# Six chunks in place of five, chunk 0 spread over the partitions by TensorE, and gathers with a clear between them

## The diff under test

Chunk 1 becomes 16 rows and one more 16-row chunk stands next to last. For chunk 0, ScalarE's queue brings the gathered rows into SBUF as 39 partitions x 256 columns (x_nat); it is rounded into x_hi and a remainder x_lo, and TensorE multiplies both with 0/1 matrices (picks, a new input) that put each field on its partitions, in PSUM: one tile for x_self, seven for x_shift. Chunk 0 stores x_nat to DRAM once and loads only x_quad from there. The first gathers after chunk 0 have a memset of 256 columns between them, 11 are issued ahead where 19 were. The weights of layer 2 are loaded after x_shift of chunk 1, and are split during layer 0 of chunk 1. There are 5 warm-up matmuls where there were 10.

```diff
-ROWS = (16, 32, 32, 32, 16)
+ROWS = (16, 16, 32, 32, 16, 16)
-FIRST_PIECES, MID_PIECES = 2, 5
+FIRST_PIECES = 2
-SHIFT_ENDS = [(2, T0 - 1, T0) if c == 1 else (T0 - 1, T0) for c in range(CHUNKS)]
+SHIFT_ENDS = [(T0 - 1, T0)] * CHUNKS
+PICKS = 1 + T0
 JOBS = [
     [
-        "0N2 4N2 2N2 6N1",
-        "0N2 2Q2 4N2 6N1",
+        "0N2 2N2 4N2 6N1",
+        "0N2 2N2 4N2 6N1",
...
-        "0N2 2S2 8N2 18N2 12Q2 10Q2 14Q2 4N2 6S2 16Q2",
-        "4Q2 0N2 12S2 10Q2 2S2 14Q2 6N2 8Q2 16S2 18N2",
+        "0N2 2S2 8N2 12N2 18N2 10S2 4Q2 14Q2 6Q2 16Q2",
+        "4Q2 0N2 12S2 10Q2 2N2 14Q2 6N2 8Q2 16S2 18N2",
...
-WARM_UP = 10
-LATE_AT = 9
-GATHERS_AHEAD = 19
-GATHERS_FROM = 2
-GATHERS_EVERY = (0, 1, 1, 1, 1)
+WARM_UP = 5
+LATE2_AT = 1
+GATHERS_AHEAD = 11
+PACE = 256
+GATHERS_FROM = 0
+GATHERS_EVERY = (0, 1, 1, 1, 1, 1)
...
+            sp.dma_start(picks_in, picks).then_inc(picks_loaded, 16)
...
-            for m in range(GATHERS[0]):
-                sp.wait_ge(emb_first_in[m], 16)
-                store_gather(0, m)
-            for piece in pieces[FIRST_PIECES:MID_PIECES]:
+            sp.wait_ge(x_nat_in, 16 * GATHERS[0])
+            sp.dma_start(x_rows(0, 0, (1, F)), x_nat).then_inc(x_stored[0], 16)
+            for piece in pieces[FIRST_PIECES:W_PIECES]:
                 load_w(*piece)
-
             sp.wait_ge(x_stored[0], 16 * STORES[0])
-            load_self(0)
-            load_shift(0)
             load_quad(0)
-            gathered_to_dram(1)
-            for piece in pieces[MID_PIECES:]:
-                load_w(*piece)
             def fetch(c):
                 wait_products(sp, 0, c - 1)
                 sp.wait_ge(x_stored[c], 16 * STORES[c])
                 load_self(c)
                 load_shift(c)
+                if c == 1:
+                    for piece in pieces[W_PIECES:]:
+                        load_w(*piece)
...
             for c, m in gathers[:GATHERS_AHEAD]:
                 gather(c, m)
+                paces += 1
+                nc.gpsimd.memset(r2[:, 0:PACE], 0.0).then_inc(paced, 1)
+                pool.wait_ge(paced, paces)
...
+            def rows_in(m):
+                fields = min(FIELDS_AT_ONCE[0], F - m * FIELDS_AT_ONCE[0])
+                row0 = m * FIELDS_AT_ONCE[0]
+                act.wait_ge(emb_first_in[m], 16)
+                act.dma_start(x_nat[row0:row0 + fields, :].rearrange("f (b d) -> f b d", d=D),
+                              emb[0][0:fields * ROWS[0], m * D:(m + 1) * D]).then_inc(x_nat_in, 16)
...
+            def spread(bank, k0, n):
+                for i in range(n):
+                    to = bank[:, i * COLS[0]:(i + 1) * COLS[0]]
+                    nc.tensor.matmul(to, pick(k0 + i), x_hi, start=True, stop=False)
+                    mm = nc.tensor.matmul(to, pick(k0 + i), x_lo, start=False, stop=True)
+                return mm
+
+            pe.wait_ge(picks_made, 1)
+            pe.wait_ge(x_hi_made, 1)
+            pe.wait_ge(x_lo_made, 1)
+            spread(self_ps, 0, 1).then_inc(self_spread, 1)
+            for j, bank in zip(jobs[0][0], shift_banks):
+                last_spread = spread(bank, PICK_SHIFT + j.t0, j.n)
+            last_spread.then_inc(shift_made, 1)
             contract(jobs[0][0], 0)
```

More of the change, by code:

```diff
@@ L77 @@
 LEFT = 64
-SHIFT_ENDS = [(2, T0 - 1, T0) if c == 1 else (T0 - 1, T0) for c in range(CHUNKS)]
+SHIFT_ENDS = [(T0 - 1, T0)] * CHUNKS
 SELF_LOADS = 2
+PICKS = 1 + T0
+PICK_SHIFT = 1
 QUADS = 4
@@ L100 @@
     [
-        "0N2 4N2 2N2 6N1",
-        "0N2 2Q2 4N2 6N1",
+        "0N2 2N2 4N2 6N1",
+        "0N2 2N2 4N2 6N1",
         "0Q2 2N2 4N2 6N1",
         "2Q2 4S2 0Q2 6N1",
+        "0Q2 2Q2 4N2 6N1",
         "4Q2 0Q2 2S2 6N1",
@@ L212, in spans, with cin_tower @@
     return list(zip((0,) + ends[:-1], ends))
-def cin_tower(nc, first_ids, ids, table, dense_t, w_top1, one_row, w_top2, b_top2, w_top3,
+def cin_tower(nc, first_ids, ids, picks, table, dense_t, w_top1, one_row, w_top2, b_top2, w_top3,
               w0a, w0b, w1, w2, biases, out):
@@ L264, in cin_tower @@
             n_split += n
[L266 to L269, removed]
+        split0 = [tiles for tiles in split_tiles if tiles[0] == 0]
+        split1a = [(layer, t0, n) for layer, t0, n in split_tiles if layer == 1 and t0 < FIRST_PIECES * W_PIECE]
+        split1b = [(layer, t0, n) for layer, t0, n in split_tiles if layer == 1 and t0 >= FIRST_PIECES * W_PIECE]
+        split2 = [tiles for tiles in split_tiles if tiles[0] == 2]
         W_AT = (0, T0, T0 + T1)
@@ L291, in cin_tower, with pick @@
         bt2_row = x_self[0:1, 2 * B:2 * B + M2]
+        assert PICKS * P + COLS[0] <= T0 * CH
+        picks_in = x_shift[0:F, 0:PICKS * P]
+        x_nat = x_shift[0:F, PICKS * P:PICKS * P + COLS[0]]
+        spare = [z_hi[PSPLIT][i][0:F].rearrange("p t n -> p (t n)") for i in (4, 3)]
+        assert PICKS == 2 * CH // P and 2 * COLS[0] <= CH
+        x_hi, x_lo = spare[1][:, 0:COLS[0]], spare[1][:, COLS[0]:2 * COLS[0]]
+        def pick(k):
+            return spare[0][:, k * P:(k + 1) * P]
         ps = [pb("ps_layer0"), pb("ps_layer1"), pb("ps_layer2")]
@@ L298, in cin_tower @@
         last_bank2 = ps[0][:, 0:COLS[LAST]]
+        shift_banks = [ps[1], ps[2], h[0], h[1]]
+        assert [(j.t0, j.n, j.kind) for j in jobs[0][0]] == [(0, 2, NAT), (2, 2, NAT), (4, 2, NAT), (6, 1, NAT)]
         assert 2 * COLS[LAST] <= CH
@@ L313, in cin_tower @@
         emb_in = [sem(f"emb_in{c}") for c in range(CHUNKS)]
+        x_nat_in = sem("x_nat_in")
+        picks_loaded = sem("picks_loaded")
+        picks_made = sem("picks_made")
+        x_hi_made = sem("x_hi_made")
+        x_lo_made = sem("x_lo_made")
+        self_spread = sem("self_spread")
+        shift_made = sem("shift_made")
         x_stored = [sem(f"x_stored{c}") for c in range(CHUNKS)]
         x_self_in = sem("x_self_in")
-        x_shift_in = [[sem(f"x_shift{c}_in{g}") for g in range(len(SHIFT_ENDS[c]))] for c in range(CHUNKS)]
+        x_shift_in = [[sem(f"x_shift{c}_in{g}") for g in range(len(SHIFT_ENDS[c]))] if c else None
+                      for c in range(CHUNKS)]
         x_quad_in = [sem(f"x_quad{c}_in") for c in range(CHUNKS)]
         self_made = sem("self_made")
+        paced = sem("paced")
         biases_in = sem("biases_in")
@@ L340, in cin_tower @@
         ps_read = [ps0_read, r01_made, r2_made]
-        STORES = [GATHERS[0] if c == 0 else 3 for c in range(CHUNKS)]
+        STORES = [1 if c == 0 else 3 for c in range(CHUNKS)]
         TOP_LOADS = 8
@@ L412, in rows_of_gathers @@
                 return bass.AP(x_dram[c].tensor, row0 * COLS[c], [[D, parts], *dims, [1, D]])
[L414 to L424, removed]
             def store_gathers(c):
@@ L511, in _ @@
             for c in range(1, CHUNKS):
-                if c > 1:
-                    gathered_to_dram(c)
+                gathered_to_dram(c)
                 fetch(c)
@@ L554, in _ @@
             gathers = [(c, m) for c in range(1, CHUNKS) for m in range(GATHERS[c])]
+            paces = 0
             for c, m in gathers[:GATHERS_AHEAD]:
                 gather(c, m)
+                paces += 1
+                nc.gpsimd.memset(r2[:, 0:PACE], 0.0).then_inc(paced, 1)
+                pool.wait_ge(paced, paces)
             gathers = gathers[GATHERS_AHEAD:]
@@ L587, in split_hi, with round_picks, round_x, copy_self0 @@
                 nc.scalar.activation(part(z_hi, j, c), z_of(j, c), ACT.Copy).then_inc(hi_made[j.kind], 1)
+            def rows_in(m):
[4 more added lines that the diff above has]
+                              emb[0][0:fields * ROWS[0], m * D:(m + 1) * D]).then_inc(x_nat_in, 16)
+            def round_picks():
+                act.wait_ge(picks_loaded, 16)
+                nc.scalar.activation(spare[0][:, 0:PICKS * P], picks_in, ACT.Copy).then_inc(picks_made, 1)
+            def round_x():
+                act.wait_ge(x_nat_in, 16 * GATHERS[0])
+                nc.scalar.activation(x_hi, x_nat, ACT.Copy).then_inc(x_hi_made, 1)
+            def copy_self0():
+                act.wait_ge(self_spread, 1)
+                nc.scalar.activation(x_self[:, 0:COLS[0]], self_ps[:, 0:COLS[0]], ACT.Copy).then_inc(self_made, 1)
             def copy_self(c):
-                act.wait_ge(x_self_in, SELF_LOADS * 16 * (c + 1))
+                act.wait_ge(x_self_in, SELF_LOADS * 16 * c)
                 nc.scalar.activation(self_ps[:, 0:COLS[c]], x_self[:, 0:COLS[c]], ACT.Copy).then_inc(self_made, 1)
@@ L637, in splits @@
                 return [j for j in jobs[layer][c] if j.split]
-            round_w(split_early)
+            round_w(split0)
+            round_picks()
+            for m in range(GATHERS[0]):
+                rows_in(m)
+            round_x()
+            copy_self0()
+            round_w(split1a)
+            round_w(split1b)
             act.wait_ge(biases_in, 16)
-            copy_self(0)
-            round_w(split_late)
             relu_h(0, 0)
+            split_hi(splits(1, 0)[0], 0)
             relu_h_turned(0, 0)
```

(43 more changed lines are left out.)

## The program it belongs to

```python
e = jnp.stack([tbl_0[ids[:, 0]], ..., tbl_38[ids[:, 38]]], axis=1)     # (1024, 39, 16)
h = x = e
for i, (W, b) in enumerate(zip(Ws, bs)):                             # three layers, L = 128
    Wr = W.reshape(F0, h.shape[1], L)
    z = jnp.einsum('bfd,bgd->bfgd', x, h)                              # products of all pairs
    cur = jax.nn.relu(jnp.einsum('bfgd,fgl->bld', z, Wr) + b[None, :, None])
    h, direct = (cur[:, :64], cur[:, 64:]) if i != 2 else (h, cur)
    outs.append(direct)
z = jnp.concatenate(outs, axis=1).sum(-1)                              # (1024, 256)
h = jnp.concatenate([z, dense_ctx], axis=1)
h = jnp.maximum(h @ W_top1 + b_top1, 0.0)
h = jnp.maximum(h @ W_top2 + b_top2, 0.0)
y = h @ W_top3
```

## The kernel as it stood

| | before |
|---|---|
| time, median of 3 runs | 202.85 us (202.05 to 206.07) |
| profiled execution: time, span of its slowest core | 204.06 us, 202.3 us |
| spans of the eight cores | 191.7 to 202.3 us |
| TensorE matmul busy | 168.6 us (83%) |
| GpSimd busy | 148.6 us (73%) |
| VectorE busy | 144.5 us (71%) |
| ScalarE busy | 118.8 us (59%) |
| DMA | 24.08 MB, 119 GB/s over the span |

### One profiled run, no edit

One profiled execution on the slowest core, in us unless ns is written; L12 is line 12 of the kernel. 1 busy time (PEld: TensorE's weight loads), 2 busy tenths in 40 slices (PEclk: granted clock), 3 DMA queues, 4 the chain that ended last, 5 costly groups with the idle time before them and its releaser, 6 DMA issues.

```text
span 202.3 us, 2110 instructions; the slowest of 8 cores (191.7 to 202.3 us)
## 1 busy us (share of the span) xinstructions
PE 168.6 (83%) x690; PEld 117.9 (58%) x690; DVE 144.5 (71%) x169; ACT 118.8 (59%) x178; POOL 148.6 (73%) x99
## 2 busy tenths in 40 slices
PE   0199127886099999759999999999999989999995
PEld 0044025773057966434566686676658846987994
DVE  0243031994395899197999799899999596999710
ACT  2133202681197776075868947997967698599411
POOL 3877775084089999455979999399799747998910
PEclk9999957699759999967999999999999999999999
DMA  4859997879997099998469998154900330000000
GB/s 68 258 80 177 193 187 85 235 214 176 225 194 102 4 197 179 169 202 160 42 134 193 203 209 167 25 124 92 221 18 0 105 115 0 2 0 3 0 0 0
DMA packets 17374, 24.08 MB, mean 119 GB/s; under 512 B 11686, under 2 KB 13502, under 8 KB 16372
## 3 DMA queue, kind: packets, MB, share of 16 engines
q1 hardware_dynamic: 16083, 23.61, 55.8%
q0 software_dynamic: 1280, 0.33, 3.1%
HBM read 23.35 MB, written 0.58 MB: 118 GB/s over the span
## 4 chain that ended last, share of the span: by engine, by line
PE 56%; DMA 23%; SPq 8%; issue 5%; ACT 4%; DVE 3%; POOL 1%; DVEq 0%; ACTq 0%
PE ps_layer L853 50%; DMA x_shift<-x_rows 11%; DMA x_quad<-x_rows 6%; DMA emb<-table,table_rows 3%; SPq L465 2%; DMA x_rows<-emb 2%; SPq L455 2%; ACT z_hiQ L587 2%; PE ps_layer L868 1%; PE ps_layer L870 1%; ACT h_turned L612 1%; DVE z_pool L749 1%; DVE z_nat L749 1%; SPq L456 1%; DMA ids_first<-first_ids 1%
## 5 line engine op out<-in xcount | busy, mean ns | idle before, releaser
L542 POOL TENSOR_TENSOR z_loQ<-z_pool,z_hiQ 128x1024 fp32r<-128x1024 f32 (+1 forms) x53 | 108.4, 2075 | 32.7 <-ACT z_hiQ L587 32.3
L587 ACT ACTIVATE z_hiQ<-z_pool 128x1024 fp32r<-128x1024 f32 (+1 forms) x53 | 48.6, 927 | 32.6 <-DVE z_pool L749 31.2
L853 PE MATMUL ps_layer<-z_nat,w_all 128*128 128x512 f32 (+2 forms) x142 | 58.0, 540 | 9.9 <-DVE z_nat L749 9.9
L853 PE MATMUL ps_layer<-z_hiQ,w_hi 128*128 128x512 f32 (+1 forms) x112 | 42.0, 387 | 11.3 <-ACT z_hiQ L587 11.3
L534 POOL DMA_INDIRECT emb<-table,table_rows x40 | 39.2, 981 | 9.0 <-issue 7.8
L853 PEld LDWEIGHTS ps_layer<-z_nat,w_all 128*128 128x128 f32 (+1 forms) x142 | 29.1, 213 | 26.1 <-issue 14.0
L853 PE MATMUL ps_layer<-z_hiQ,w_lo 128*128 128x512 f32 (+1 forms) x112 | 38.7, 357 | 0.0
L853 PE MATMUL ps_layer<-z_loQ,w_hi 128*128 128x512 f32 (+1 forms) x112 | 33.1, 395 | 0.1
L853 PEld LDWEIGHTS ps_layer<-z_hiQ,w_hi 128*128 128x128 f32 x112 | 21.6, 193 | 18.3 <-ACT z_hiQ L587 10.7
L853 PEld LDWEIGHTS ps_layer<-z_loQ,w_hi 128*128 128x128 f32 x112 | 19.5, 189 | 7.4 <-issue 4.5
L853 PEld LDWEIGHTS ps_layer<-z_hiQ,w_lo 128*128 128x128 f32 x112 | 21.8, 194 | 3.6 <-issue 1.0
(11 more groups left out here) (57 smaller groups left out, 170.4 us busy)
## 6 DMA issues: line engine op xcount, KB each, us to landing
x_quad<-x_rows SPq DMA_DIRECT2D x6, 640.0 KB, 17.4
x_quad<-x_rows SPq DMA_DIRECT2D x6, 576.0 KB, 17.4
w_all<-w SPq DMA_DIRECT2D x8, 320.0 KB, 6.0
x_shift<-x_rows SPq DMA_DIRECT2D x4, 468.0 KB
x_shift<-x_rows SPq DMA_DIRECT2D x2, 936.0 KB
x_quad<-x_rows SPq DMA_DIRECT2D x4, 320.0 KB, 7.6
x_quad<-x_rows SPq DMA_DIRECT2D x4, 288.0 KB, 6.9
emb<-table,table_rows POOLq DMA_INDIRECT x40, 5.9
```

Source lines behind the costliest of these rows:

```text
L542: nc.gpsimd.tensor_tensor(part(z_lo, j, c), z_of(j, c), part(z_hi, j, c).bitcast(F32), ALU.subtract).then_inc(lo_made[PSPLIT], 1)
L587: nc.scalar.activation(part(z_hi, j, c), z_of(j, c), ACT.Copy).then_inc(hi_made[j.kind], 1)
L853: mm = nc.tensor.matmul(bank, w[0:rows, at + t, :], z[:, t, :], start=first and n == 0, stop=last and n == len(tiles) - 1)
```

## Timing with the edit

Slower: a run takes 6.3% more time than it did.

| | before | after |
|---|---|---|
| time, median | 202.45 us (4 runs) | 214.93 us (4 runs) |
| ratio after to before | | 1.0633, interval 1.0556 to 1.0711 |
| spans of the eight cores | 191.7 to 202.3 us | 206.0 to 213.3 us |
| TensorE matmul busy, slowest core | 168.6 us | 173.2 us |
| GpSimd busy, slowest core | 148.6 us | 157.6 us |

The forecast was 186 us, faster; the change makes the kernel 6% slower.

What follows compares the result with a forecast made beforehand. The prediction took the start to set the time, with TensorE the bound once fed. It summed 65 + 106 + 10 + 4 to 185 to 186 us and predicted 186 us, range 178 to 196.

Steps and rivals of the forecast that it cites:

- TensorE bounds once it is fed, and the start starves: Kernel before: one 32-row chunk takes 34.0 us with only TensorE on the chain; ahead of that TensorE waits for transfers.
- Chunk 0's products at 19 us, its layer 1 at 29, chunk 1's x_shift at 38: Start: gathers landed by 12.0 us, then hop, rounding, 16 short matmuls; layer 1 at 29 instead of 35; chunk 1's gathers first.
- Chunk 2's layer 0 near 60 us: After chunk 1's x_shift: transfers bind, about 4.4 MB at 206 GB/s with some gaps, bringing this layer near 60 us.
- Its side-by-side matmul 5 us later, near 65: Chunk 2: its side-by-side matmul comes near 65 us, after its layer 0 near 60.
- What remains then is 106.3 + 10 + 2 to 4 us, about 120: From chunk 2's matmul: 106.3 us as before from 95.97, about 10 for 16 rows more, 2 to 4 fixed costs.
- 7 us of loss: Kernel before, from chunk 1's side-by-side matmul at 61.15 us: next one 34.8 us later despite a 16-row layer 2; some 7 lost.
- The fixed costs of smaller chunks: Smaller chunks cost a further 2 to 4 us in fixed costs of ScalarE and VectorE.
- The gathers cost GpSimd little, as it waits there anyway: GpSimd: the paced gathers cost it little; no term for them in the sum.
- The other side: Chunk 2's x_shift only at 80 us, VectorE later behind TensorE with halved chunks; ends at 205 us; chance of slower 0.04.

Runs made afterwards that it cites:

- both edits: Kernel after with 15 gathers ahead in place of 11 and the split of layer 2's weights behind the products of chunk 1's layer 0: 208.4 us.

## Review

### Why the prediction was wrong

**The main cause.** The change issues 11 gathers ahead of GpSimd's first subtraction (the step that makes the low part of a product tile) where the kernel before issued 19, and puts each of the rest behind one subtraction. In the stage from chunk 2's side-by-side matmul to chunk 3's, GpSimd then alternates a subtraction of 2.4 us and a gather of 0.95 us and sets the pace. With 15 ahead in place of 11, and nothing else changed, this stage fell from 35.8 to 31.4 us (mean of the cores), the mean span of the cores from 209.3 to 202.7 us, and the kernel from 214.9 to 206.2 and 210.4 us. It also works on five chunks: with 15 ahead such a stage took 36.2 us and with 19 ahead 34.0, as in the kernel before. These 6.6 us are the larger half of the 12.8 us by which the mean span of the cores grew.

The sizes fit. In the slowest core seven gathers stand on the chain of that stage, 0.96 us each with 0.16 us of gap, 7.8 us together. With 15 ahead three are left; four fewer should give 4.5 us, and the stage shortened by 4.4.

**The second cause.** A chunk of 32 rows near the end became two of 16. From chunk 3's side-by-side matmul to the end, less the work of the 16 rows by which the two kernels differ there, it takes 77.1 us in place of 72.2; with five chunks put back it took 72.2 again. Some 2 us of the difference are TensorE's own (in the slowest cores it is busy for 88.5 less 17.0 us, against 69.3 before). The rest is its idle time, above all in the last stage (two layers 2 and one layer 1 of the last chunks): 5.0 us of 36.0, where it had been idle for 2.5 of 39.9. Somewhat over 1 us of the loss is left over ahead of chunk 3.

**Point by point**, for the slowest core, where the forecast's 65 + 120 us became 83.5 + 129.8:

- *TensorE bounds once it is fed, and the start starves.* Right for the kernel before. But from it the forecast took that every microsecond won at the start reaches the end. It doesn't: with five chunks, the spread, and 19 gathers ahead, layer 1 of chunk 0 started some 9 us earlier, and the kernel took 202.5 us in its one time (before: 200.1 to 204.6), with a median core of 197.7 us against 195.2. The next wait, x_shift of chunk 1, ended no earlier, and chunk 1's side-by-side matmul came 3.5 us later in the mean. What holds it there was not separated.
- *Chunk 0's products at 19 us, its layer 1 at 29, chunk 1's x_shift at 38.* Right within 2 us: 19.35, 28.4 and 39.6 us.
- *Chunk 2's layer 0 near 60 us.* The step that failed first, and the largest part of the miss: x_shift of chunk 2 came at 73.0 us. The forecast counted only bytes over a rate, 4.4 MB at 206 GB/s, and a few microseconds of gaps. From 38 to 73 us the core moved 5.4 MB, since x_quad of chunk 2 was issued right behind x_shift and shared the queues; at 206 GB/s that would be 26 us, and most of the other 9 are the stretch from 48 to 58 us, in which the queues moved 39 GB/s (an estimate from these rates). In it SyncE waited for the last gather of chunk 2, issued at 44.1 behind four subtractions and landed at 52.2, and then for a store; the load behind them took 14.5 us. Taking the gathers out of it brought x_shift only 1.8 us in the mean, and with the products of chunk 1 also made in one go 2.5 us (mean of four cores). What held the rest was not isolated; the trace with both edits has the stores of chunk 2's rows, issued from 38.7 us, behind the weights of layer 2 and x_quad of chunk 1 in the same queues, and the loads that need them start at 52.4.
- *Its side-by-side matmul 5 us later, near 65.* It took 10.5 us, to 83.5. Seven of the 27 tiles of a 32-row chunk, at the 34.0 us that TensorE takes for all, are already 8.8 us (an estimate).
- *What remains then is 106.3 + 10 + 2 to 4 us, about 120.* It was 129.8 us. The forecast had itself read 7 us of loss in the stage of before that starts at 61 us, and then let the same stage of the new kernel run at TensorE's full rate, about 28 us (34.0 less 16 rows of layer 2). It took 35.8. The fixed costs of smaller chunks were mis-sized: 4.9 us in the tail alone, where 2 to 4 were put down, and they were laid to ScalarE and VectorE, while nearly half is TensorE's own time.
- *The gathers cost GpSimd little, as it waits there anyway.* Wrong, and the largest single cause of the loss against the kernel before. It stood in the sum at nothing, and in the slowest core the stage lost about 8 us to it. GpSimd was busy for 32.9 of the 35.8 us of that stage, which a share of 73% over the whole span hides.
- *The other side.* It named four gathers behind the subtractions and x_shift of chunk 2 at 80 us, and ended at 205 us, with a chance of 0.04. The four gathers were there, and with x_shift already at 73 us the kernel was even slower than that, since the gathers' cost to the subtractions was not in it.

The Trainium skill, in "Perfetto Trace Analysis", section "DMA Instruction — SWDGE (GPSIMD)", says that the end shown for a DMA that GpSimd issues is when its descriptors are written, not when the data has moved. The trace agrees: the gather at 44.08 us is shown with 0.96 us, and what waits for it goes on 8.1 us later.

### What to carry to other kernels

An engine that issues transfers between pieces of its own work pays for them in the stage where that work sets the pace; read its busy time by stage, and issue what is left while it still waits for its first piece. Time won at the very start is worth only what the next wait lets through: before building it, look up what that wait ends on (here the gathers and transfers of chunk 1), and whether the change brings that one forward too. When a forecast divides bytes by a rate, look up when the queues will have work at all: 10 us at 39 GB/s were most of the lateness of x_shift here. Cutting a chunk near the end to let something start sooner has a price of its own, 4.9 us here, that can be read from the stages behind the start.

### What the runs showed that was not expected

- Where gathers follow one another without a clear between them, an engine can stand still in cores 0 to 3, and it did not in cores 4 to 7. In the new kernel without clears, VectorE idles for 13.6 to 16.5 us behind its first subtraction, and for 2.4 us in cores 4 to 7 (next product at 30.7 to 32.9 us with six chunks and 30.2 to 33.0 with five, where it otherwise mostly comes at 18 to 20). The kernel before has no clears either, and there it is ScalarE: in cores 0 to 3 it goes on 3.9 to 7.8 us after TensorE's last matmul of chunk 0's layer 0, in cores 4 to 7 at once. Kernel before, core 0 (TensorE ends at 33.3 us):

```profile
27.16 6.15 PE L853 MATMUL ps_layer<-z_nat,w_all 128*128 128x256 f32 x14 [7.61 <-issue]
37.20 0.89 ACT L604 ACTIVATE h_straight<-ps_layer,bias 64x256 f32<-64x256 f32 x2 [15.15 <-remote]
```

  In all twelve such cores the stand-still ended 1 to 5 us after the last gather of the unbroken row was issued. The trace names no queue of the same core as what ended it, and what holds the engines was not found. With the clears one core in the six-chunk kernels had its first product at 24 us, and none later. So part of the earlier layer 1 in cores 0 to 3 is the clears' doing, not the spread's; the slowest cores of the kernel before, 5 and 7, are not among them.
- Behind the start, a stage takes the same time in every core: 35.8 or 35.9 us in all eight cores of the kernel after, 25.6 or 25.7 and 36.0 or 36.1 us for the last two. All of the spread between cores, 7.3 us, comes from the first 84 us, in which transfers decide.
